# Two homes each for the tokens and the convolution, and VectorE's taps dealt out to several places of its queue

## The chip, the core and the metric

The kernel runs on one core of a Trainium2 chip. The metric is device time of one execution in microseconds, the median of several runs. The core has five engines with queues of their own: TensorE (PE in the profile; PEld is its weight load), VectorE (DVE), ScalarE (ACT), GpSimd (POOL) and SyncE (SP, which here only issues transfers). They meet through semaphores.

## The reference, cut to what matters

Four batches of 1024 tokens of 192 channels go through a token mixer, a causal attention with a second-order feature map, and a mixture of eight experts with a tridiagonal solve behind it. The change touches the first lines of the mixer:

```python
h = jnp.transpose(x, (0, 2, 1))
h = jax.lax.conv_general_dilated(h, w_dw, window_strides=(1,), padding='SAME', ...,
                                 feature_group_count=d) + b_dw[None, :, None]      # 7 taps, depthwise
h = jnp.einsum('od,bds->bos', w_pw[:, :, 0], h) + b_pw[None, :, None]              # pointwise
h = jax.nn.relu(h)
h = jax.lax.reduce_window(h, -jnp.inf, jax.lax.max, (1, 1, 2), (1, 1, 2), 'VALID') # 512 tokens left
y = jnp.real(jnp.fft.fft2(jnp.transpose(h, (0, 2, 1))))
return (y - mu) * jax.lax.rsqrt(var + EPS) * gamma + beta                          # then attention, experts
```

## The kernel before, in words

Channels lie on partitions while the mixer runs: a long chunk of 128 channels (chunk 0) and a short one of 64 (chunk 1), which is held twice so that it fills 128 partitions, the second copy two tokens on. A batch passes through `front` (pointwise product, pooling, channel transform, token transform, normalisation), `project` (queries, keys, values) and `attend`. The function `order` writes these stages in one order for all engines: front(0), project(0), front(1), attend(0), project(1), front(2), attend(1), project(2), front(3), attend(2), project(3), attend(3). Each engine's queue is written out by hand in that order; on TensorE `front(b)` is `pointwise(b)` and `transform(b)`, and the first ones stand in an order of their own. Within a queue nothing overtakes.

The depthwise convolution of a batch is seven taps, each a multiply-add of the shifted tokens `xin` with one weight per channel into `conv` (long chunk) or `conv_s` (short chunk). They are made in three ways. On VectorE `convolve(b)` is a chain of one `tensor_scalar` (L790) and six `scalar_tensor_tensor` (L793), with an empty marker instruction (L796) behind it that raises `conv_done`. On TensorE `sum_taps(b)` makes the short chunk of batches 0 and 1 as seven products with diagonal matrices `taps` (L1597), which ScalarE copies to `conv_s` (`copy_taps`, L716). On GpSimd `add_taps` makes half of batch 1's long chunk: six products with the weights (L578), one start (L581) and six additions (L586).

There is one home for the tokens (`xin`) and one for the convolution (`conv`, `conv_s`), so the load of batch b waits until the taps of b-1 have read the tokens (`load_x`, L471 to L477), and the taps of b wait until `pointwise(b-1)` has read the convolution. `keep_clock(n)` issues n products of zeros on TensorE (L1359), fills that nothing uses; `WARM_CONV` and `WARM_FOLD` count them around pointwise(0).

Other names: `pool(b)` is VectorE's pooling (L825 to L831), `untangle` (L850 on) takes up the token transform, `normalise` runs `layernorm` twice (L801 to L815, whose steps L806 to L813 work on 128x4 values), its last step raises `xn_ready` (L901), for which TensorE's transposes (L1473, L1476) wait; `sums(b, g)` (L863) adds up the attention of a third of the heads, and `turn_attended` (L1467) turns all three thirds; `divide` (L952, L955) follows it on VectorE. `sum_tiles` is L872 to L877, `count_keys` L884.

Of the kernel before, what the change touches and what calls it, by code (L numbers as in the profile page):

```python
# [5 lines left out]
P = 128  # L6
# [3 lines left out]
ALU = mybir.AluOpType  # L10
# [3 lines left out]
B, S, D = 4, 1024, 192  # L14
DC = D // 2
DL = D - 128
TAPS = 7
# [86 lines left out]
def build(nc, t):  # L104

    with ExitStack() as ctx:
# [66 lines left out]
        xin = w2[:, at:at + 2 * (S + 2 * HALO)].rearrange("p (c n) -> p c n", c=2)  # L173
# [6 lines left out]
        at += 4 * N  # L180
        assert at <= E * HC * D
# [23 lines left out]
        conv = wide[:, 0:S]  # L205
        conv_s = wide[:, S:S + N]
# [28 lines left out]
        x2_all = sb("x2_all", [P, TT, D])  # L235
        stats = sb("stats", [P, NT, 6])
# [98 lines left out]
        s_x = sem("x_loaded")  # L335
# [6 lines left out]
        zeroed, idle_zeroed = sem("buffers_zeroed"), sem("idle_operand_zeroed")  # L342
        conv_done = sem("conv_done")
        tap_weighted, tap_added = sem("tap_weighted_on_gpsimd"), sem("tap_added_on_gpsimd")
# [93 lines left out]
        WARM_START, WARM_CONV, WARM_FOLD = 26, 26, 20  # L438
# [27 lines left out]
        def _(sp):  # L466
# [3 lines left out]
            def load_x(b):  # L470
                if b > 0:  # L471
                    sp.wait_ge(tap_sums_done, min(b, 2))
                    sp.wait_ge(conv_done, 2 * b)
                sp.dma_start(xin[:, 0, HALO:HALO + S], t["x"][b, 0:P, :]).then_inc(s_x, 16)
                for h in range(2):
                    first = HALO - 2 * h
                    sp.dma_start(xin[rows_of(h), 1, first:first + S], t["x"][b, P:D, :]).then_inc(s_x, 16)  # L477

            load_x(0)
            for dst, name in FRONT:  # L480
                load(dst, name, s_wf)
            for dst, name in ATTN:
                load(dst, name, s_wa)
            load_x(1)
            def front(b):
                if 0 < b < B - 1:
                    load_x(b + 1)
# [70 lines left out]
        def _(pool):  # L558
            minus_one = pool.to_reg(-1.0)
            nc.gpsimd.memset(idle[:], 0.0).then_inc(idle_zeroed, 1)  # L560
            nc.gpsimd.memset(xin[:, :, 0:HALO - 2], 0.0).then_inc(pool_step, 1)
            nc.gpsimd.memset(xin[:, 0, HALO - 2:HALO], 0.0).then_inc(pool_step, 1)
            nc.gpsimd.memset(xin[:, :, HALO + S:], 0.0).then_inc(zeroed, 1)
            nc.gpsimd.memset(va[:], 0.0).then_inc(pool_step, 1)
            pool.wait_ge(pool_step, 3)
            nc.gpsimd.memset(va[:, :, :, HD:HD + 1], 1.0).then_inc(zeroed, 1)

            def front(b):
                if b == 0:
                    add_taps()  # L570

            def add_taps():
                half = slice(S // 2, S)
                weighted = probs[:, TAPS * P:TAPS * P + (TAPS - 1) * (S // 2)].rearrange("p (k n) -> p k n", k=TAPS - 1)
                pool.wait_ge(s_wc, 16 * len(CONV))
                pool.wait_ge(s_x, 96)
                for tap in range(1, TAPS):
                    nc.gpsimd.tensor_scalar(weighted[:, tap - 1, :], xin[:, 0, tap + S // 2:tap + S],  # L578
                                            wdw[:, 0, tap:tap + 1], None, ALU.mult).then_inc(tap_weighted, 1)
                pool.wait_ge(pw_done, 2)  # L580
                nc.gpsimd.tensor_scalar(conv[:, half], xin[:, 0, S // 2:S], wdw[:, 0, 0:1], vec2[:, 0, 0:1],  # L581
                                        ALU.mult, ALU.add).then_inc(tap_added, 1)
                for tap in range(1, TAPS):
                    pool.wait_ge(tap_weighted, tap)
                    pool.wait_ge(tap_added, tap)
                    nc.gpsimd.tensor_tensor(conv[:, half], conv[:, half], weighted[:, tap - 1, :], ALU.add  # L586
                                            ).then_inc(tap_added if tap < TAPS - 1 else conv_done, 1)
# [49 lines left out]
        def _(act):  # L637
# [35 lines left out]
            def project(b):  # L673
                if b == 0:
                    copy_taps(1)
# [1201 lines left out]
```

## Time and profile before

| what | us |
|---|---|
| median of 3 runs | 417.85 |
| lowest and highest run | 416.19, 421.58 |
| profiled execution, its own time | 414.12 |
| its span in the profile | 412.3 |
| PE busy | 366.2 (89%) |
| DVE busy | 278.0 (67%) |
| ACT busy | 147.3 (36%) |
| POOL busy | 107.2 (26%) |

The rows further down are all from the one profiled execution; the runs were timed without a profile. A busy share is an average over stages with different limits, so the stage is what is read: which wait ends last there. Times are counted from the start of the span.

### The profile page before, as it was taken

What the parts mean: (1) busy time and instruction counts of PE and PEld (TensorE: products, weight loads), DVE (VectorE), ACT (ScalarE), POOL (GpSimd) and SP (SyncE); (2) the same over time, 40 slices, a digit from 0 to 9 for tenths busy, and PEclk for the clock granted to TensorE, in tenths of its full rate; (3) what the DMA queues carried; (4) which work ended last, traced back from release to release, by engine and by line L of the source; (5) the groups of instructions that cost most, each with busy time, mean ns of one, the idle gap of its engine ahead of it and who ended that gap; (6) DMA issues with size and microseconds to landing.
All of it is one profiled execution on the core that took longest, in us unless ns stands there. A gap on an engine that the chain in (4) does not pass through costs nothing.

```text
span 412.3 us, 7861 instructions
## 1 busy us (share of the span) xinstructions
PE 366.2 (89%) x2744; PEld 262.1 (64%) x2745; DVE 278.0 (67%) x881; ACT 147.3 (36%) x291; POOL 107.2 (26%) x141
## 2 busy tenths in 40 slices
PE   7997799999989979999989987898899999997273
PEld 4483278447563655636764366797799888986251
DVE  6699998962589996893151896367456556556884
ACT  1001031973048521484435611643343334441000
POOL 2079100540016200162002324103443344422000
PEclk9999899999999999999977988879999999999555
DMA  8668301200000000004930002200411111113504
GB/s 259 234 193 309 102 2 34 70 4 2 0 2 2 1 2 0 2 2 172 350 102 29 2 14 98 81 2 32 166 49 54 45 45 49 51 45 57 173 2 153
DMA packets 21427, 30.77 MB, mean 75 GB/s; under 512 B 9732, under 2 KB 17860, under 8 KB 20884
## 3 DMA queue, kind: packets, MB, share of 16 engines
q1 hardware_dynamic: 17668, 24.22, 18.0%
q0 software_dynamic: 2208, 5.29, 4.4%
q10 hardware_dynamic: 1520, 0.86, 0.8%
q8 instruction: 18, 0.29, 0.3%
q14 instruction: 13, 0.11, 0.1%
HBM read 24.39 MB, written 5.96 MB: 74 GB/s over the span
## 4 chain that ended last, share of the span: by engine, by line
PE 65%; DVE 21%; ACT 4%; DMA 4%; issue 3%; DVEq 0%; POOL 0%; ACTq 0%; POOLq 0%
PE upper L1684 10%; PE ring L1670 6%; PE ring L1515 6%; PE upper L1533 5%; PE ring L1674 4%; DVE wide L793 3%; PE ring L1429 3%; PE upper L1590 2%; PE ring L1410 2%; PE upper L1359 2%; PE ring L1415 2%; PE upper L1515 2%; PE upper L1597 2%; PE ring L1435 2%; PE upper L1467 2%
## 5 line engine op out<-in xcount | busy, mean ns | idle before, releaser
L600 POOL TENSOR_SCALAR_AFFINE_SELECT probs<-probs 128x256 f32<-128x256 f32 (+1 forms) x54 | 28.2, 527 | 153.0 <-ACT probs L665 152.7
L744 ACT ACTIVATE probs<-ring,qk 128x128 f32<-128x128 f32 x138 | 38.2, 378 | 55.8 <-PE ring L1674 30.7
L1684 PE MATMUL upper<-w,probs 128*128 x276 | 51.7, 339 | 3.2 <-DVE probs L1157 1.8
L665 ACT ACTIVATE probs<-ring,ones 128x1024 f32<-128x1024 f32 (+1 forms) x45 | 43.9, 1014 | 19.4 <-PE ring L1515 19.3
L1684 PEld LDWEIGHTS upper<-w,probs 128*128 128x128 f32 x276 | 46.1, 196 | 5.3 <-issue 5.0
L1515 PE MATMUL ring<-qk 32*128 32x512 f32 (+3 forms) x276 | 43.3, 519 | 3.0 <-ACT probs L665 2.7
L616 POOL DMA_INDIRECT ffn_by_token<-probs,target x23 | 23.1, 1004 | 71.8 <-DVE probs L1165 64.6
L1670 PE MATMUL ring<-xsT,qk 128*128 128x128 f32 x276 | 37.0, 285 | 0.9 <-ACT xsT L736 0.9
L793 DVE SCALAR_TENSOR_TENSOR wide<-w,wdw,wide 128x1024 f32<-128x1024 f32 (+1 forms) x36 | 36.0, 1049 | 0.4
L1670 PEld LDWEIGHTS ring<-xsT,qk 128*128 128x128 f32 x276 | 34.1, 197 | 2.5 <-issue 1.3
L1515 PEld LDWEIGHTS ring<-qk 32*128 32x128 f32 x276 | 18.8, 194 | 24.7 <-ACT probs L665 14.4
L1157 DVE TENSOR_TENSOR probs<-upper,oT 128x192 f32<-128x192 f32 x23 | 8.2, 358 | 34.9 <-PE upper L1684 33.8
L608 POOL DMA_INDIRECT probs<-tokens,source x23 | 23.3, 1015 | 23.0 <-DVE source L1076 8.9
L1533 PE MATMUL upper<-probs,va 128*32 128x512 f32 (+3 forms) x240 | 26.0, 525 | 1.9 <-POOL probs L600 1.9
L1674 PE MATMUL ring<-xsT,qk 64*128 64x128 f32 x276 | 21.7, 290 | 0.0
L1359 PE MATMUL upper<-idle 128*128 128x256 bf16 x122 | 19.5, 328 | 1.2 <-POOL idle L560 1.2
L1141 DVE COPY qk<-w1a 128x768 f32 x23 | 12.9, 560 | 9.9 <-issue 9.2
L1674 PEld LDWEIGHTS ring<-xsT,qk 64*128 64x128 f32 x276 | 17.3, 188 | 2.9 <-issue 0.2
L1359 PEld LDWEIGHTS upper<-idle 128*128 128x128 bf16 x122 | 13.9, 118 | 6.7 <-issue 2.4
L1515 PE MATMUL upper<-qk 32*128 32x384 f32 (+2 forms) x108 | 16.2, 404 | 0.0
L1429 PE MATMUL ring<-xT,wqk 128*128 128x256 f32 x64 | 15.8, 390 | 0.0
L578 POOL TENSOR_SCALAR probs<-w,wdw 128x512 f32<-128x512 f32 x6 | 10.2, 1708 | 20.0 <-DMA w<-in_x 20.0
(345 smaller groups left out, 665.1 us busy)
## 6 DMA issues: line engine op xcount, KB each, us to landing
w<-in_w SPq DMA_DIRECT2D x1, 4608.0 KB, 15.6
w1a<-in_w1a SPq DMA_DIRECT2D x1, 3072.0 KB, 10.5
w<-in_x SPq DMA_DIRECT2D x4, 512.0 KB, 3.7
w<-in_x SPq DMA_DIRECT2D x8, 256.0 KB, 4.8
w1b<-in_w1b SPq DMA_DIRECT2D x1, 1536.0 KB, 14.0
tokens<-x_all SPq DMA_DIRECT2D x4, 384.0 KB, 8.7
x_all<-ffn_by_token SPq DMA_DIRECT2D x4, 384.0 KB, 4.5
wide<-scores_linear SPq DMA_DIRECT2D x1, 1024.0 KB, 4.6
```

The lines of the kernel that those rows point to most:

```text
L600: nc.gpsimd.affine_select(diag, diag, heads + [[1, P]], ALU.is_ge, minus_one, base=0, channel_multiplier=-1).then_inc(p_ready, 1)
L608: nc.gpsimd.indirect_dma_start(xs[i % 2], None, x2_dram[0:N * (B - 1 if i < SURE else B), :], bass.IndirectOffsetOnAxis(source[:, i:i + 1] ...
L665: nc.scalar.activation(squares(b, n), score_bank(b, n)[:, :, 0:unit_width(n)], ACT.Square, bias=ones[:, 0:1], scale=0.25).then_inc(sq_done, 1)
L744: nc.scalar.activation(hT[slot][:, c, :], ring[slot][:, c % 2, P * (c // 2):P * (c // 2) + P], ACT.Gelu_apprx_tanh, bias=b1_col[slot][:, c ...
L793: ins = nc.vector.scalar_tensor_tensor(dst, src, w, dst, ALU.mult, ALU.add)
L1359: nc.tensor.matmul(bank[:, 0:2 * P], idle[:, 0:P], idle[:], start=True, stop=True)
L1429: nc.tensor.matmul(out[:, h, 2 * P * i:2 * P * i + 2 * P], wqk[:, 0, 2 * r + i, :], xT_long[:, 2 * P * h:2 * P * h + 2 * P], start=(i == 0 ...
L1515: last = nc.tensor.matmul(bank[:, i, at:at + N - P * j], qk[rows, K_OF[g], P * j:P * j + P], qk[rows, Q_OF[g], P * j:N], start=True, stop= ...
L1533: last = nc.tensor.matmul(att[g % 2][QUAD * q:QUAD * q + QUAD, P * j:N], va[:, j, h, :], squares(b, u)[:, i, at:at + N - P * j], start=(j ...
L1670: nc.tensor.matmul(out[c], w1_wide[slot][:, P * c:P * c + P], xsT[slot][:, 0, :], start=(c < 2), stop=False)
L1674: last = nc.tensor.matmul(out[c], w1_pair[slot][rows, P * (c // 2):P * (c // 2) + P], xsT[slot][rows, 1, :], start=False, stop=(c >= HC - 2))
L1684: last = nc.tensor.matmul(att[2][:, 0:D], hT[slot][:, c, :], w2[:, bass.ds((e * HC + c) * D, D)], start=(c == 0), stop=(c == HC - 1))
```

## The change

The tokens get a second home, in the upper part of `x2_all`, whose use comes later, and the convolution a second one, `tail_conv`, behind the last table in `w2`. Batches 0 and 2 use the first homes, 1 and 3 the second; batch 1's tokens are loaded at the start, ahead of the two cosine tables. GpSimd makes no taps. Batch 1's long chunk is made by VectorE alone, batch 2's short chunk by diagonal products on TensorE into the bank `misc`. VectorE's chains are cut into pieces (`add_taps(b, c, some)`) that stand at several places of its queue; the last tap raises `conv_done` itself, and the marker is gone. On TensorE the taps of batch 1's short chunk are cut into pieces of 2, 2 and 3, `WARM_FOLD` is gone and `WARM_CONV` is 6.

```diff
-        conv = wide[:, 0:S]
-        conv_s = wide[:, S:S + N]
+        conv = [wide[:, 0:S], tail_conv[:, 0:S]]
+        conv_s = [wide[:, S:S + N], tail_conv[:, S:S + N]]
...
+        xin.append(x2_all[:].rearrange("p t d -> p (t d)")[:, TT * D - 2 * (S + 2 * HALO):]
+                   .rearrange("p (c n) -> p c n", c=2))
...
-        WARM_START, WARM_CONV, WARM_FOLD = 26, 26, 20
+        WARM_START, WARM_CONV = 26, 6
...
             def load_x(b):
-                if b > 0:
-                    sp.wait_ge(tap_sums_done, min(b, 2))
-                    sp.wait_ge(conv_done, 2 * b)
+                if b > 1:
+                    sp.wait_ge(tap_sums_done, b - 1)
+                    sp.wait_ge(conv_done, 2 * (b - 1))
+                home = xin[b % 2]
...
             load_x(0)
-            for dst, name in FRONT:
+            for dst, name in FRONT[0:2]:
+                load(dst, name, s_wf)
+            load_x(1)
+            for dst, name in FRONT[2:]:
                 load(dst, name, s_wf)
             for dst, name in ATTN:
                 load(dst, name, s_wa)
-            load_x(1)
+            load_x(2)
...
             def project(b):
                 if b == 0:
                     copy_taps(1)
+                    copy_taps(2)
...
-            def convolve(b, halves=(0, 1)):
...
+            def add_taps(b, c, some):
+
+                home = xin[b % 2]
+                dst = conv[b % 2] if c == 0 else in_pairs(conv_s[b % 2])
+                if some[0] == 0:
+                    dve.wait_ge(s_x[b], 48)
+                    if b > 1:
+                        dve.wait_ge(pw_done, 2 * b - 2)
+                for tap in some:
+                    src = home[:, 0, tap:tap + S] if c == 0 else of_parity(home[:, 1, tap:tap + S], 0)
+                    w = wdw[:, c, tap:tap + 1]
+                    if tap == 0:
+                        ins = nc.vector.tensor_scalar(dst, src, w, vec2[:, 0, c:c + 1], ALU.mult, ALU.add)
+                    else:
+                        st.settle()
+                        ins = nc.vector.scalar_tensor_tensor(dst, src, w, dst, ALU.mult, ALU.add)
+                    if tap < TAPS - 1:
                         st.mark(ins)
-                st.settle()
-                nc.vector.tensor_scalar(nz[:, 0:1], nz[:, 0:1], 1.0, None, ALU.mult).then_inc(conv_done, len(halves))
+                    else:
+                        ins.then_inc(conv_done, 2 if b < 3 else 1)
...
             def front(b):
+                if b == 0:
+                    add_taps(1, 0, range(0, 3))
+                if b == 2:
+                    add_taps(3, 0, range(3, 6))
                 pool(b)
                 if b == 0:
-                    convolve(1, (0,))
+                    add_taps(1, 0, range(3, TAPS))
+                    add_taps(2, 0, range(0, 1))
                 if b == 1:
                     sum_tiles(0)
-                    convolve(2)
+                    add_taps(2, 0, range(1, 5))
                     dve.wait_ge(s_wa, 16 * len(ATTN))
                     count_keys(0)
+                    add_taps(2, 0, range(5, TAPS))
...
                     sums(b - 1, 1)
                     if b == 2:
-                        convolve(3)
+                        add_taps(3, 1, range(0, 4))
                     sums(b - 1, 2)
...
                     sum_tiles(b)
+                    if b == 1:
+                        add_taps(3, 0, range(0, 3))
+                    if b == 2:
+                        add_taps(3, 0, range(6, TAPS))
+                        add_taps(3, 1, range(4, TAPS))
                     divide(b - 1)
...
             sum_taps(0)
             keep_clock(WARM_CONV)
+            pe.wait_ge(s_x[1], 48)
+            sum_taps(1, range(0, 2))
             pe.wait_ge(s_wf, 16 * len(FRONT))
             pointwise(0)
-            keep_clock(WARM_FOLD)
+            sum_taps(1, range(2, 4))
             transform(0)
-            pe.wait_ge(s_x, 96)
-            sum_taps(1)
-            pe.wait_ge(y_done, 1)
+            sum_taps(1, range(4, TAPS))
             keep_clock(8, misc)
             pointwise(1)
+            pe.wait_ge(s_x[2], 48)
+            sum_taps(2)
             pe.wait_ge(s_wa, 16 * len(ATTN))
             project(0)
```

In `project(0)` TensorE also waits, behind the transposes and ahead of its ten fills into `misc`, for ScalarE's third copy of taps.

VectorE between the convolution of batch 0 and the untangling of batch 0 (`w2` is the tile that holds `xin`, the tables and `tail_conv`; `x2_all` holds batch 1's tokens), before:

```order
L793 SCALAR_TENSOR_TENSOR wide<-w2,wdw,wide 128x1024 x6
L796 TENSOR_SCALAR nz<-nz 128x1
L825 TENSOR_REDUCE pooled<-ring0 128x2x256
...
L831 TENSOR_TENSOR w2<-pooled_s 64x128
L790 TENSOR_SCALAR wide<-w2,wdw,vec2 128x512
L793 SCALAR_TENSOR_TENSOR wide<-w2,wdw,wide 128x512 x6
L796 TENSOR_SCALAR nz<-nz 128x1
L850 COPY y<-ring1 128x2x97
```

The same place in the changed kernel:

```order
L783 SCALAR_TENSOR_TENSOR wide<-w2,wdw,wide 128x1024 x6
L780 TENSOR_SCALAR w2<-x2_all,wdw,vec2 128x1024
L783 SCALAR_TENSOR_TENSOR w2<-x2_all,wdw,w2 128x1024 x2
L816 TENSOR_REDUCE pooled<-ring0 128x2x256
...
L822 TENSOR_TENSOR w2<-pooled_s 64x128
L783 SCALAR_TENSOR_TENSOR w2<-x2_all,wdw,w2 128x1024 x4
L780 TENSOR_SCALAR wide<-w2,wdw,vec2 128x1024
L841 COPY y<-ring1 128x2x97
```

Three taps of batch 1 moved ahead of the pooling, four and the first of batch 2 stand behind it, all over 1024 columns; both markers are gone.

TensorE from the token transform of batch 0 to its transposes in project(0), before:

```order
L1415 MATMUL ring1<-gh,w2 128x95 x2
L1597 MATMUL upper<-w2,probs 128x512 x7
L1359 MATMUL upper<-idle 128x256 x8
L1373 MATMUL upper<-wide,wpw 128x512 x2
...
L1383 MATMUL upper<-wide,wpw 64x512 x2
L1473 MATMUL ring0<-ident,xn 128x128 x4
```

and in the changed kernel:

```order
L1417 MATMUL ring1<-gh,w2 128x95 x2
L1600 MATMUL upper<-x2_all,probs 128x512 x3
L1361 MATMUL upper<-idle 128x256 x8
L1375 MATMUL upper<-w2,wpw 128x512 x2
...
L1385 MATMUL upper<-w2,wpw 64x512 x2
L1600 MATMUL upper<-w2,probs 128x512 x7
L1476 MATMUL ring0<-ident,xn 128x128 x4
```

Three of batch 1's seven products are left at the first place, and seven of batch 2 are new between pointwise(1) and the transposes.

VectorE from the end of normalise(2) to the division of project(2), before:

```order
L863 TENSOR_TENSOR oT<-upper,prefT 128x512
L790 TENSOR_SCALAR wide<-w2,wdw,vec2 128x1024
L790 TENSOR_SCALAR wide<-w2,wdw,vec2 128x512
L793 SCALAR_TENSOR_TENSOR wide<-w2,wdw,wide 128x1024
...
L793 SCALAR_TENSOR_TENSOR wide<-w2,wdw,wide 128x512
L796 TENSOR_SCALAR nz<-nz 128x1
L863 TENSOR_TENSOR oT<-upper,prefT 128x512
...
L952 RECIPROCAL rden<-upper 128x48
```

and in the changed kernel:

```order
L854 TENSOR_TENSOR oT<-upper,prefT 128x512
L780 TENSOR_SCALAR w2<-x2_all,wdw,vec2 128x512
L783 SCALAR_TENSOR_TENSOR w2<-x2_all,wdw,w2 128x512 x3
L854 TENSOR_TENSOR oT<-upper,prefT 128x512
...
L783 SCALAR_TENSOR_TENSOR w2<-x2_all,wdw,w2 128x1024
L783 SCALAR_TENSOR_TENSOR w2<-x2_all,wdw,w2 128x512 x3
L954 RECIPROCAL rden<-upper 128x48
```

Of fourteen taps between the two sums four short ones are left; one long and three short ones stand behind the sums, ahead of the division, and six long ones stand at earlier places.

## Rows read from the trace of the kernel before

**Rows 1.** Chain of waits: start, length, engine, tile, line, count

```profile
41.11 1.19 DVE ny L813
...
49.17 0.17 DVE ny L813
...
138.13 11.54 DVE wide L793 x12
```

**Rows 2.** Timeline of VectorE, first batch: start, length, line, operation, count [idle before]

```profile
8.20 7.89 DVE L793 SCALAR_TENSOR_TENSOR wide<-w,wdw,wide 128x1024 f32<-128x1024 f32 x6
...
19.68 1.23 DVE L825 TENSOR_REDUCE pooled<-ring 128x512 f32<-128x1024 f32 x1 [3.34 <-PE ring L1377]
...
24.30 0.29 DVE L831 TENSOR_TENSOR w<-pooled_s 64x128 f32<-64x128 f32 x1
...
33.13 1.14 DVE L801 BATCH_NORM_STATS2 stats<-y 128x6 f32<-128x192 f32 x4
...
42.33 1.25 DVE L815 TENSOR_SCALAR y<-y,mv,ny 128x192 f32<-128x192 f32 x4
...
45.59 1.14 DVE L801 BATCH_NORM_STATS2 stats<-h_all 128x6 f32<-128x192 f32 x4
...
49.37 1.25 DVE L815 TENSOR_SCALAR xn<-h_all,mv,ny 128x192 f32<-128x192 f32 x4
```

**Rows 3.** Timeline of GpSimd, taps of batch 1

```profile
22.71 10.16 POOL L578 TENSOR_SCALAR probs<-w,wdw 128x512 f32<-128x512 f32 x6 [19.95 <-DMA w<-in_x]
...
33.89 8.38 POOL L586 TENSOR_TENSOR wide<-wide,probs 128x512 f32<-128x512 f32 x6
```

**Rows 4.** Timeline of TensorE, first batch

```profile
16.61 1.96 PE L1373 MATMUL ring<-wide,wpw 128*128 128x512 f32 x4
...
21.62 2.36 PE L1359 MATMUL upper<-idle 128*128 128x256 bf16 x20
...
25.00 0.35 PE L1399 MATMUL ring<-dft_c,pooled_s 64*128 64x97 f32 x1
...
31.05 6.50 PE L1597 MATMUL upper<-w,probs 128*128 128x512 f32 x14
...
37.38 1.03 PE L1359 MATMUL upper<-idle 128*128 128x256 bf16 x8
...
42.42 2.78 PE L1373 MATMUL upper<-wide,wpw 128*128 128x512 f32 x4 [4.00 <-POOL wide L586]
...
50.95 0.63 PE L1473 MATMUL ring<-ident,xn 128*128 128x128 f32 x4 [1.78 <-DVE nz L901]
```

**Rows 5.** Timeline of TensorE, attend(1) and project(2)

```profile
138.96 0.86 PE L1533 MATMUL upper<-w,va 128*32 128x256 f32 x16
...
150.61 1.53 PE L1467 MATMUL upper<-ident,oT 128*128 128x128 f32 x12 [2.47 <-DVE oT L863]
```

**Rows 6.** Groups by form, taps on VectorE: count | busy us, mean ns

```profile
L793 DVE SCALAR_TENSOR_TENSOR wide<-w,wdw,wide 128x1024 f32<-128x1024 f32 x18 | 23.4, 1300 | 0.2
L793 DVE SCALAR_TENSOR_TENSOR wide<-w,wdw,wide 128x512 f32<-128x512 f32 x18 | 14.4, 798 | 0.2
...
L790 DVE TENSOR_SCALAR wide<-w,wdw,vec 128x1024 f32<-128x1024 f32 x3 | 2.4, 808 | 0.1
```

**Rows 7.** Timeline of VectorE, project(1) and pool(2)

```profile
101.49 0.46 DVE L952 RECIPROCAL rden<-upper 128x48 f32<-128x48 f32 x1 [7.43 <-PE upper L1467]
...
107.47 1.23 DVE L825 TENSOR_REDUCE pooled<-ring 128x512 f32<-128x1024 f32 x1 [4.32 <-PE ring L1377]
```

**Rows 8.** Sine table: its issue on SyncE, and KB and us to landing

```profile
4.00 0.43 SPq L468 DMA_DIRECT2D w<-in_sin_n x1
...
w<-in_sin_n SPq DMA_DIRECT2D x1, 512.0 KB, 6.7
```

**Rows 9.** Stretches: us, busy us of PE, PEld, DVE, ACT, POOL, granted clock, DMA share, GB/s

```profile
42.00:51.00 9.00, 6.81 (x17) 1.69 (x18) 8.38 (x32) 0.00 (x0) 0.27 (x1) 0.81 0.36 117
...
150.00:172.00 22.00, 20.39 (x140) 13.95 (x140) 15.93 (x53) 3.06 (x6) 0.00 (x0) 1.00 0.00 1
```

More of the change, by code:

```diff
@@ L332, in build @@
         sc_dram = dram("scores_linear", (B * N,))
-        s_x = sem("x_loaded")
+        s_x = [sem(f"x_loaded{b}") for b in range(B)]
         s_wc = sem("conv_weights_loaded")
@@ L560, in _ @@
             nc.gpsimd.memset(idle[:], 0.0).then_inc(idle_zeroed, 1)
-            nc.gpsimd.memset(xin[:, :, 0:HALO - 2], 0.0).then_inc(pool_step, 1)
-            nc.gpsimd.memset(xin[:, 0, HALO - 2:HALO], 0.0).then_inc(pool_step, 1)
-            nc.gpsimd.memset(xin[:, :, HALO + S:], 0.0).then_inc(zeroed, 1)
+            for home in xin:
+                nc.gpsimd.memset(home[:, :, 0:HALO - 2], 0.0).then_inc(margins_zeroed, 1)
+                nc.gpsimd.memset(home[:, 0, HALO - 2:HALO], 0.0).then_inc(margins_zeroed, 1)
+                nc.gpsimd.memset(home[:, :, HALO + S:], 0.0).then_inc(margins_zeroed, 1)
             nc.gpsimd.memset(va[:], 0.0).then_inc(pool_step, 1)
-            pool.wait_ge(pool_step, 3)
+            pool.wait_ge(pool_step, 1)
             nc.gpsimd.memset(va[:, :, :, HD:HD + 1], 1.0).then_inc(zeroed, 1)
             def front(b):
[L569 to L587, printed above, removed]
+                pass
             def project(b):
@@ L1132, in _ @@
                                     ).then_inc(taps_ready, 1)
-            dve.wait_ge(zeroed, 1)
-            dve.wait_ge(pool_step, 2)
-            convolve(0)
+            dve.wait_ge(margins_zeroed, 6)
+            add_taps(0, 0, range(TAPS))
             order(front, project, attend)
@@ L1593, in logits, with sum_taps @@
                 last.then_inc(lg_done, 1)
-            def sum_taps(b):
-                for tap in range(TAPS):
-                    last = nc.tensor.matmul(att[b], taps[:, tap, :], of_parity(xin[:, 1, tap:tap + S], 0),
+            def sum_taps(b, some=range(TAPS)):
+                for tap in some:
+                    last = nc.tensor.matmul(misc if b == 2 else att[b], taps[:, tap, :],
+                                            of_parity(xin[b % 2][:, 1, tap:tap + S], 0),
                                             start=(tap == 0), stop=(tap == TAPS - 1))
-                last.then_inc(tap_sums_done, 1)
+                if some[-1] == TAPS - 1:
+                    last.then_inc(tap_sums_done, 1)
             pe.wait_ge(idle_zeroed, 1)
             keep_clock(WARM_START)
-            pe.wait_ge(s_x, 48)
-            pe.wait_ge(zeroed, 1)
-            pe.wait_ge(pool_step, 2)
+            pe.wait_ge(s_x[0], 48)
+            pe.wait_ge(margins_zeroed, 6)
             pe.wait_ge(taps_ready, 1)
```

54 lines of the change are left out of this document (21 added, 33 removed).

## The prediction

> **What bounds the kernel now.** I read the chain of waits first, then the timelines of VectorE, GpSimd and TensorE at the two places where that chain leaves TensorE, then the table of groups by form. In the chain the reader is to see one instruction at two prices, L813 on 128x4 values at 1.19 us and then at 0.17, in the two normalisations of batch 0, and 11.54 us of taps near 138 us [rows 1].
>
> The first place. The first normalisation lasts from 33.13 to the start of its last step at 42.33, 9.20 us; the second, the same instructions, takes 3.78 (45.59 to 49.37) [rows 2]. What differs is GpSimd, whose six additions for batch 1 run from 33.89 to 42.27 [rows 3]. So VectorE loses 5.4 us there. TensorE meanwhile ends batch 1's diagonal products, fills with eight idle products, stands 4.00 us for GpSimd's half of the convolution and then runs pointwise(1), slowly; its transposes of batch 0 begin at 50.95, as soon as VectorE has normalised [rows 4].
>
> The second place. In project(2) TensorE stands 2.47 us for VectorE's last attention sums (L863), which queue behind all of convolve(3) [rows 5]. The values that these sums need were done at 138.96 + 0.86 = 139.8 [rows 5].
>
> **The change, first place.** Five steps.
>
> (1) The marker instruction behind the taps goes. The last tap of batch 0 ends at 16.09, and the first product of pointwise(0) starts at 16.61, behind the marker and two signals [rows 2, 4]. Now the tap itself signals; I take 0.25 of the 0.5: 16.4. TensorE is ready by then: of 26 fills ahead of it 20 go, at 0.13 each (eight in 1.03 [rows 4]) 2.6, and two taps of batch 1's short chunk come, at 0.9 each (seven from 31.05 to 37.38 [rows 4]) 1.8. This needs batch 1's tokens by 14.6 and the front weights by 16.4; both are bounded below.
>
> (2) VectorE does three taps of batch 1 ahead of pool(0). A tap on 1024 columns takes 1.31 (six in 7.89 [rows 2]), the first of a chain, of another form, 0.81 [rows 6]. 16.1 + 0.8 + 2.6 = 19.5, and pool(0) starts at 19.68 now [rows 2]: hidden, 0.1 early. pool(0) ends at 24.59 [rows 2], then at 24.5. TensorE gives 20 fills (2.36, from 21.62) for two taps (1.8); the channel transform then waits for pool(0) and not for fills, and its product L1399 goes from 25.00 to some 24.7 [rows 4]. So the token transform ends at 30.7, where its successor starts at 31.05 now [rows 4].
>
> (3) VectorE's other four taps and the first of batch 2: 4 x 1.31 + 0.8 = 6.1, from 24.5 until 30.6, just ahead of the transform's end. The first normalisation then takes 3.8 instead of 9.2. From 33.13 - 0.3 = 32.8: 36.6; plus 3.3 for scaling (42.33 to 45.59), 3.8 for the second, 1.6 to the transposes (49.37 to 50.95) [rows 2, 4]: 45.3.
>
> (4) TensorE's own road to the same transposes: from 30.7 three taps (2.7) and eight fills (1.0), 34.4; ScalarE's copy of the products lies beside the fills. pointwise(1) at the full clock takes what pointwise(0) took, 5.0 (16.61 to the fills at 21.62 [rows 4]), 39.4. Then all seven taps of batch 2's short chunk, new work, 6.3: 45.8. That is later than VectorE's 45.3, so these products become the bound by half a microsecond. The transposes go from 50.95 to 45.8: **5.1 us**. ScalarE's third copy sits ahead of its copy of the transposes and makes that some 0.3 late; ten fills, 1.3, stand behind the transposes on TensorE, so it costs nothing. With a cover shorter than that it would cost its 0.3.
>
> (5) The taps that move into later waits must fit them. Batch 2's other six, 7.9, stand where its chain of twelve stood, which in batch 3 takes 11.54 [rows 1]: it fits. Batch 3's first three, 0.8 + 2.6 = 3.4, go into a wait of 7.43; the next three, 3.9, into one of 4.32 [rows 7]: it fits by 0.4. If it did not, pool(2) and all behind it would come that much later.
>
> **Second place.** Ahead of the last sums now stand four short taps instead of fourteen. A short tap takes 0.8 [rows 6], so 3.2 from some 136.6, 139.8: with the values. The other four of the last batch (1.3 + 3 x 0.8 = 3.7) stand behind sum_tiles(2), done by about 146, ahead of the attention's transposes. TensorE's stand of 2.47, from 148.1 on [rows 5], goes whole, since the sums are then long done. What is late next is TensorE's own order. **2.5 us**.
>
> Sum: 5.1 + 2.5 = 7.6. Everything behind is the same program, shifted. The span goes from 412.3 to 404.7, the profiled execution from 414.1 to 406.5. That one lies 3.7 below the median of the runs shown (417.85); taken off the median: **410.2**, 1.8% less.
>
> **Loads, bounded.** Batch 1's megabyte now stands ahead of the two cosine tables. The last of these is issued at 4.00 and lands 6.7 later, at 10.7 [rows 8]. The same megabyte today takes at most 6.6, from the end of batch 0's taps, 16.09, to GpSimd's start on it at 22.71 [rows 2, 3]. So the tables land between 10.7 and 17.3, 0.9 too late at the worst; I take nothing, since the 6.6 holds a latency that is paid once. Batch 1 itself lands ahead of the tables.
> The Trainium skill (DMA: Bandwidth & Descriptors, Queues, rings and completion order) states that descriptors of one ring are consumed in ring order. By that the tables would bear the whole megabyte, the 17.3 end and a gain of 6.7; no row places it between the ends, and the 0.9 stays in the range.
>
> **Rivals.**
> *More than 2%.* Behind the stand of 4.00 us, the first four products of pointwise(1) took 2.78 where those of pointwise(0) took 1.96 [rows 4]; the stretch from 42 to 51 had a granted clock of 0.81, a mixture of 2.4 and 1.2 GHz [rows 9]. That cost is hidden today. The stand in project(2) [rows 5] could do the same in other executions, and there it would lie on the path. Such a fall costs at least those 0.8, at most 2.0 for a pointwise of 5.0 in the same proportion; I take 1.6. The change removes both stands: gain 9.2, time 408.6. Against it: the stretch from 150 to 172, behind the second stand, has a granted clock of 1.00 [rows 9].
> The Trainium skill (TensorE: Matmul & The Clock Gate, HAM oscillation) says that idle gaps drop the clock, which is warmed up anew behind them. The first stand agrees, the second not.
>
> *The normalisation stays slow.* If something else than GpSimd stretches it, the loads of the expert weights for one, the first place gives 0.3 and the sum is 2.8: 415.1. Against it: batch 0's taps, under the first loads, took 1.31 each, and the mean of all is 1.30 [rows 2, 6].
>
> *Slower.* TensorE's queue now holds a wait for batch 1's tokens ahead of pointwise(0), and everything stands behind it. If these landed when they do now, 22.7 [rows 3], two taps more would put pointwise(0) at 24.5 instead of 16.4: 8.1 lost against 7.6 won, 418.4. It costs from a landing past 14.6 on, and the gain is gone at 22.2. Against it: they are issued at about 4 and not 16, behind the first batch and two small tables. For a loss over 2% they would have to land past 30.
>
> **How the numbers follow.** The forecast's case, gain 6.7 to 8.2: 0.62. More: 0.21. Slow normalisation, or part of the front lost: 0.13. Late tokens: 0.04. About 2% (8.4 us) is what a measurement of this kernel can tell; the runs before differ by 5.4 among themselves, so 0.16 of the forecast's 0.62 may read as over 2%. Faster 0.37, within 0.60, slower 0.03. Range: from 405.5 (9.2 won and a median 3 lower, as the runs before allow) to 414.2 (half of the gain lost).
>
> **What would show it.** Right: no GpSimd work ahead of the first selects; every 128x4 step of batch 0's normalisations near 0.17; pointwise(1) from about 34.4 at the full clock; seven diagonal products directly ahead of the transposes, these at 45.8; no stand of TensorE in project(2). Wrong: pointwise(0) later than 16.5 (loads); taps that end behind what VectorE waited for (a cover too short); steps of 1.2 us in the first normalisation; transposes that wait for VectorE.

## The result and the profile after

The changed kernel takes 404.58 us (median of four executions, 401.64 to 408.70) against 417.31 of the kernel before, a ratio of 0.970 with a 95% interval of 0.963 to 0.976: 3% faster, where 410.2 had been predicted, and 0.9 below the low end of the range. Repeated beside the kernel before on two other chips it took 405.25 against 416.66 and 407.29 against 419.37 (experiments 1 and 10). Medians count all executions, while ratios with an interval compare only those within 1.5% of the fastest of their kernel, so for kernels that spread wider the two can disagree. The profiled execution took 401.64 (span 399.8), 12.5 less than the one before.

The two places are as forecast. VectorE's timeline of the first batch [rows 1, 2]: the first normalisation goes from 32.77 to 36.54, 3.77 where it was 9.20, and its 128x4 steps take 0.16 to 0.17.

```profile
32.77 1.14 DVE L792 BATCH_NORM_STATS2 stats<-y 128x6 f32<-128x192 f32 x4
...
35.16 0.16 DVE L804 SCALAR_TENSOR_TENSOR ny<-nz,ny 128x4 f32<-128x4 f32 x1
...
36.54 1.25 DVE L806 TENSOR_SCALAR y<-y,mv,ny 128x192 f32<-128x192 f32 x4
...
44.87 0.15 DVE L892 COPY nz<-xn 128x1 f32<-128x1 f32 x1
```

GpSimd's last work before the attention's selects is a memset at 2.69; the 10.16 and 8.38 of [rows 3] are gone. TensorE's timeline, same stretch and then project(2) [rows 4, 5]:

```profile
16.54 1.96 PE L1375 MATMUL ring<-wide,wpw 128*128 128x512 f32 x4
...
34.35 2.07 PE L1375 MATMUL upper<-w,wpw 128*128 128x512 f32 x4
...
39.46 6.57 PE L1600 MATMUL upper<-w,probs 128*128 128x512 f32 x14
45.87 0.60 PE L1476 MATMUL ring<-ident,xn 128*128 128x128 f32 x4
...
142.10 0.92 PE L1489 MATMUL ring<-wv,xT 64*128 64x192 f32 x8
142.95 1.53 PE L1470 MATMUL upper<-ident,oT 128*128 128x128 f32 x12
```

The transposes of batch 0 come at 45.87 (50.95 before: 5.08), directly behind the seven new products, a microsecond after VectorE was done at 44.87. Those of project(2) follow their predecessor without a stand, at 142.95 (150.61 before): 7.66 in all, where 7.6 had been forecast. The clock of 42 to 51 us, 0.81 in [rows 9], is whole:

```profile
42.00:51.00 9.00, 9.00 (x48) 5.28 (x47) 8.45 (x28) 1.45 (x3) 0.00 (x0) 1.00 0.38 98
```

The other 4.8 lie behind, where the same program runs. There the experts start: GpSimd gathers a tile of tokens for an expert, a slot; TensorE turns it, and multiplies it by the expert's first matrix (up products) and second (down products). TensorE's timeline in the kernel before (first slot's transposes, first and third group of up products; L1590 are the last logits, which choose the experts, L1684 a down product):

```profile
254.47 0.30 PE L1660 MATMUL upper<-ident,probs 128*128 128x128 f32 x1 [1.78 <-DMA probs<-tokens,source]
...
255.44 2.90 PE L1670 MATMUL ring<-xsT,qk 128*128 128x128 f32 x12 [0.31 <-ACT xsT L736]
...
265.11 3.38 PE L1590 MATMUL upper<-wgm,x2T 96*128 96x9 f32 x16 [1.33 <-ACT x2T L727]
268.34 4.08 PE L1684 MATMUL upper<-w,probs 128*128 x12
...
272.62 1.58 PE L1670 MATMUL ring<-xsT,qk 128*128 128x128 f32 x12
```

The same rows after:

```profile
245.07 0.30 PE L1666 MATMUL upper<-ident,probs 128*128 128x128 f32 x1 [0.44 <-DMA probs<-tokens,source]
...
246.42 1.50 PE L1676 MATMUL ring<-xsT,qk 128*128 128x128 f32 x12
...
254.57 1.95 PE L1593 MATMUL upper<-wgm,x2T 96*128 96x9 f32 x16 [1.32 <-ACT x2T L721]
256.38 3.10 PE L1690 MATMUL upper<-w,probs 128*128 x12
...
259.98 2.04 PE L1676 MATMUL ring<-xsT,qk 128*128 128x128 f32 x12
```

From the first up products to the third group: 17.18 before, 13.56 after. Before, TensorE stands 1.78 for the first gathered slot, and then the up products, the logits and the down products take up to twice as long. The stretches (columns of [rows 9]) say why, first before, then after:

```profile
255.00:258.40 3.40, 3.08 (x16) 2.77 (x14) 2.98 (x18) 0.57 (x2) 1.90 (x2) 0.52 0.13 39
...
265.50:272.00 6.50, 6.50 (x26) 6.50 (x26) 1.24 (x7) 2.87 (x4) 0.00 (x0) 0.50 0.01 3
```

```profile
246.00:250.00 4.00, 3.82 (x37) 3.61 (x38) 3.55 (x21) 1.50 (x2) 1.88 (x2) 1.00 0.23 69
...
257.50:260.90 3.40, 3.40 (x15) 3.40 (x14) 1.43 (x7) 1.54 (x3) 0.00 (x0) 0.50 0.00 0
```

The kernel before runs there at 1.2 GHz for some ten microseconds, the changed one for some three; a stretch at 1.2 instead of 2.4 GHz is called a fall of the clock here. And the gather of the kernel before is slower: issued at 249.73, used at 254.47, 4.74; after, 241.52 to 245.07, 3.55 (GpSimd's timeline, before and after).

```profile
249.73 1.58 POOL L608 DMA_INDIRECT probs<-tokens,source  x1 [8.86 <-DVE source L1076]
```

```profile
241.52 1.59 POOL L600 DMA_INDIRECT probs<-tokens,source  x1 [7.36 <-DVE source L1078]
```

What goes with the delay stands in the transfers. In the kernel before, 47 of its 48 packets (q0) run from 252.0 to 252.95; then comes an 8 KB transfer of instructions (q14), and behind it the last, small packet, and the next slot's gather:

```profile
DMA packets 7, 0.03 MB, mean 82 GB/s; under 512 B 1, under 2 KB 1, under 8 KB 6
## 3 DMA queue, kind: packets, MB, share of 16 engines
q0 software_dynamic: 6, 0.02, 19.3%
q14 instruction: 1, 0.01, 5.5%
```

That is the view of 252.95 to 253.3. The changed kernel has such a transfer at the end of its gather too; this is the view of 244.37 to 244.8, behind the 40 packets from 243.8 on:

```profile
DMA packets 9, 0.01 MB, mean 29 GB/s; under 512 B 7, under 2 KB 7, under 8 KB 8
## 3 DMA queue, kind: packets, MB, share of 16 engines
q14 instruction: 1, 0.01, 5.5%
q0 software_dynamic: 8, 0.00, 3.2%
```

By the packets' times the difference is finer. In the kernel before the gather's last packet starts at 253.26, as the transfer (252.96 to 253.27) ends, and TensorE starts 1.2 behind it; in the changed one it starts at 244.54, inside the transfer (244.38 to 244.76), and TensorE 0.5 behind it. The same holds for the other four traces of the kernel before that are unedited in this part (1.2 in each), and for five more of the changed kernel and its variants (0.5 to 0.6).

So two theories: **A**, falls of TensorE's clock come by chance, differently in each execution; **B**, the change itself shortens the part behind, by taking that transfer out of the gather's way, and with it TensorE's stand and the clock fall. A third, **C**, joined later: TensorE's pauses in the two changed places bring falls behind them.

### The profile page after: what moved, and what is told of

It reads as the page before. It is cut to its first block, busy times and chain, and to the rows that moved or that the text cites. A ratio compares the mean times of both kernels' runs of the same rounds, so it can differ in the third digit from the quotient of the medians.

```text
span 399.8 us, 7781 instructions
## 1 busy us (share of the span) xinstructions
PE 362.6 (91%) x2718; PEld 256.7 (64%) x2719; DVE 269.9 (68%) x872; ACT 147.6 (37%) x292; POOL 88.8 (22%) x131
## 4 chain that ended last, share of the span: by engine, by line
PE 79%; DVE 8%; ACT 5%; DMA 4%; issue 3%; POOL 1%; ACTq 0%; DVEq 0%; POOLq 0%
PE upper L1690 11%; PE ring L1518 8%; PE upper L1536 7%; PE ring L1676 7%; PE upper L1600 5%; PE ring L1680 4%; PE ring L1432 4%; PE upper L1518 3%; PE ring L1438 2%; PE ring L1412 2%; PE upper L1593 2%; ACT probs L657 2%; PE ring L1417 2%; ACT probs L738 1%; PE ring L1486 1%
## 5 line engine op out<-in xcount | busy, mean ns | idle before, releaser
L592 POOL TENSOR_SCALAR_AFFINE_SELECT probs<-probs 128x256 f32<-128x256 f32 (+1 forms) x54 | 29.0, 541 | 184.7 <-ACT probs L657 184.4
L1690 PE MATMUL upper<-w,probs 128*128 x276 | 50.7, 334 | 3.3 <-DVE probs L1159 1.7
L1690 PEld LDWEIGHTS upper<-w,probs 128*128 128x128 f32 x276 | 45.0, 192 | 5.4 <-issue 5.2
L1676 PE MATMUL ring<-xsT,qk 128*128 128x128 f32 x276 | 36.0, 281 | 0.6 <-ACT xsT L730 0.6
L783 DVE SCALAR_TENSOR_TENSOR w<-x_all,wdw,w 128x1024 f32<-128x1024 f32 (+1 forms) x18 | 20.4, 1140 | 0.6
L1680 PEld LDWEIGHTS ring<-xsT,qk 64*128 64x128 f32 x276 | 17.2, 187 | 2.8
L783 DVE SCALAR_TENSOR_TENSOR wide<-w,wdw,wide 128x1024 f32<-128x1024 f32 x12 | 15.4, 1282 | 0.5
L1361 PE MATMUL upper<-idle 128*128 128x256 bf16 x82 | 14.5, 347 | 1.2 <-POOL idle L569 1.2
L1600 PE MATMUL upper<-w,probs 128*128 128x512 f32 x28 | 13.1, 618 | 1.7 <-DVE probs L1133 1.7
```

The source lines that it names most:

```text
L592: nc.gpsimd.affine_select(diag, diag, heads + [[1, P]], ALU.is_ge, minus_one, base=0, channel_multiplier=-1).then_inc(p_ready, 1)
L783: ins = nc.vector.scalar_tensor_tensor(dst, src, w, dst, ALU.mult, ALU.add)
L1600: last = nc.tensor.matmul(misc if b == 2 else att[b], taps[:, tap, :], of_parity(xin[b % 2][:, 1, tap:tap + S], 0), start=(tap == 0), stop ...
L1676: nc.tensor.matmul(out[c], w1_wide[slot][:, P * c:P * c + P], xsT[slot][:, 0, :], start=(c < 2), stop=False)
L1680: last = nc.tensor.matmul(out[c], w1_pair[slot][rows, P * (c // 2):P * (c // 2) + P], xsT[slot][rows, 1, :], start=False, stop=(c >= HC - 2))
L1690: last = nc.tensor.matmul(att[2][:, 0:D], hT[slot][:, c, :], w2[:, bass.ds((e * HC + c) * D, D)], start=(c == 0), stop=(c == HC - 1))
```

## Experiments

All times in us. "First up to third" and "gather" are measured as above, "the stage" from the first logits product (207.6 before, 200.0 after) to the third up group: 65.0 before, 60.0 after.

**1. The changed kernel again** (no edit).

> The changed kernel once more, unedited, for more runs. Theory A: 7.6 us come from the change as forecast (5.1 ahead of the transposes of batch 0, 2.5 in project(2)); the other 4.9 of the profiled execution are TensorE's clock behind 211 us of the kernel before (cold stretches at the logits and at the first expert tiles, and a first gather that landed 1.2 us sooner), which an execution of either kernel may have or not. Then the runs fall into groups, one near 402 with a mean granted clock of 0.946 and one near 407 with 0.928. Rival B: the change itself shortens the part behind, so all runs lie near 402 with the high clock.

Median 405.25 against 416.66, ratio 0.974 (0.967 to 0.980). The seven executions spread from 402.4 to 410.3 and form no two groups. In the trace the clock falls at other places (9 to 12, 63 to 70, 124 to 128), and the logits start at 206.9, not 200.0; yet gather 3.55, first up to third 14.0. So chance moves an execution by 7, in the part ahead, and the experts' start keeps its length: by this trace A holds for the spread, not for the difference.

**2. GpSimd beside the normalisation.**

```diff
+                    pool.wait_ge(y_done, 1)
+                    for k in range(6):
...
+                        nc.gpsimd.tensor_tensor(area[:, 0, :], area[:, 0, :], area[:, (k + 1) % 6, :], ALU.add
...
```

Nothing uses these sums of 128x512 values; ScalarE waits for them ahead of attend(0).

> The changed kernel with six additions of 128x512 on GpSimd that nothing uses, started when batch 0 is untangled; ScalarE waits for them ahead of attend(0). Theory: GpSimd's additions stretch the normalisation's small steps: 1.2 us for one in two instead of 0.17, the first normalisation 9 us instead of 3.8, the transposes of batch 0 at 50 to 51 us instead of 45.9, and the whole 4.5 to 5 us slower. Rival: loads stretched it, so the steps stay at 0.17 and the time stays that of the changed kernel.

410.63, ratio to the kernel before 0.991 (0.986 to 0.996): 5.4 above experiment 1. VectorE's timeline (the additions run from 34.29 to 42.75):

```profile
36.45 1.14 DVE L801 BATCH_NORM_STATS2 stats<-y 128x6 f32<-128x192 f32 x4
...
38.04 0.91 DVE L806 TENSOR_SCALAR nx<-mv 128x4 f32<-128x4 f32 x1
...
39.18 1.11 DVE L811 TENSOR_TENSOR nz<-ny 128x4 f32<-128x4 f32 x1
40.32 0.16 DVE L812 SCALAR_TENSOR_TENSOR nz<-nz,nx 128x4 f32<-128x4 f32 x1
40.52 1.13 DVE L813 SCALAR_TENSOR_TENSOR ny<-nz,ny 128x4 f32<-128x4 f32 x1
...
43.60 1.25 DVE L815 TENSOR_SCALAR y<-y,mv,ny 128x192 f32<-128x192 f32 x4
```

Of the seven 128x4 steps beside the additions four take 0.9 to 1.1, and the normalisation takes 7.15 instead of 3.77. That GpSimd's work stretches it is shown, and the prediction's rival "the normalisation stays slow" falls. The 3.4 are not all of the 5.4: TensorE stands 3.49 for VectorE in this trace, and a fall of the clock lies about that stand's end (51 to 58). The statistics, with one input, kept their 1.14. The Trainium skill (SBUF — State Buffer, Who interferes with whom) has a VectorE instruction with two SBUF inputs contend with a GpSimd instruction that reads SBUF, and one with a single input not, unless it is of a kind, TENSOR_SCALAR among them, that can take both ports; these rows agree, and a TENSOR_SCALAR on 128x4 took 0.91 here.

**3. Second place undone**: all fourteen taps of batch 3 again between the head sums.

```diff
...
-    add_taps(3, 1, range(0, 4))
+    add_taps(3, 0, range(TAPS))
+    add_taps(3, 1, range(TAPS))
...
```

> The changed kernel with its second place undone: all 14 taps of batch 3 stand again between the head sums of batch 1. The sum by terms (the second place is worth 2.5): project(2)'s transposes some 3 later, at about 145.5 to 146, and the kernel 2.5 to 3 above the changed kernel's 405, so about 408. Theory C (TensorE's pauses in the two places of the kernel before also bring falls of its clock behind them, which the profiled execution before did not show at a costly place): 3.5 to 6 above it, 408.5 to 411, with a mean granted clock lower by 0.005 or more than the changed kernel's 0.935.

411.29, ratio to the kernel before on that chip 0.979 (0.970 to 0.988): 4 to 6 above the changed kernel on other chips. Its trace:

```profile
148.37 1.53 PE L1464 MATMUL upper<-ident,oT 128*128 128x128 f32 x12 [2.96 <-DVE oT L854]
```

5.4 later than in the changed kernel; 1.9 of that was there at project(1) (88.4 against 86.5, behind a clock fall near 63). The rest, 3.5, is the place: more than 2.5, since here the two chains of taps follow each other and take 14.4 (13.1 in the kernel before). The time lies where C had it, but the mean clock, 0.932, is not lower by 0.005, and the trace has no fall behind the stand: C is not needed here, nor excluded.

**4. TensorE's pauses filled in the kernel before**, those of batch 0 and, in another kernel, the stand of project(2).

```diff
-    keep_clock(8, misc)
+    keep_clock(34, misc)
     pointwise(1)
+    keep_clock(12, misc)
```

> The kernel before, with 26 more idle products ahead of pointwise(1) and 12 behind it, so that TensorE has no pause between 38 and 51 us; VectorE's and GpSimd's work is unchanged and the transposes of batch 0 still come at about 51. Sum by terms: TensorE did not decide there, so the same time within 1 (416 to 417), and a mean clock higher by at most 0.004 (3.4 us at half clock out of 412). Theory C: 2 to 3 faster than the kernel before on the same chip, at a clock higher by 0.006 to 0.01, because the fall that the pause brings lies at a costly place in most executions.

```diff
+    if b == 2:
+        keep_clock(16, misc)
     turn_attended(b - 1)
```

> The kernel before, with 16 idle products (2.06 us at full clock) in TensorE's stand of 2.47 ahead of project(2)'s transposes; the stand's end, set by VectorE, is unchanged. Sum by terms: the same time within 0.5 as the kernel before on the same chip. Theory C (a fall of the clock behind this stand, as the prediction's rival had it): 1 to 2 faster, with a clock higher by 0.004 or more.

415.96 and 418.77 against 418.97; ratios 0.999 (0.994 to 1.005) and 0.989 (0.984 to 0.995). In each, the median and the ratio disagree: the first gains 3.0 in the median only, the second in the ratio only. Nor did the first close its pause: TensorE still stands 2.71 ahead of pointwise(1), whose first four products take 2.99, with a fall from 45 to 48. C is not settled by them. A fall between 41 and 58 is in all eleven traces of the kernel before and its variants, and of the changed kernel's nine only in experiment 2's, where GpSimd brought the stand back; so at the first place the traces bear C out, and what the fall costs there is not shown. For the second place the traces are plainer: from project(1)'s start to the logits the kernel before takes 116.0, twice, without a fall (91.6 to 207.6, and in the first kernel here 92.7 to 208.7), the changed one 113.5; 2.5 and no more. Falls in this stretch are common in both kernels and lengthen it to between 117.3 and 118.9, and to between 115.1 and 116.7.

**5. Fills at the experts' start**, in both kernels.

```diff
  output(B - 1)
+ keep_clock(12, ring[1][:, 0, :])        # ahead of the first slot
...
+ keep_clock(10, att[2])                  # ahead of the last batch's logits
```

> The kernel before, with 12 idle products on TensorE ahead of the first expert tiles and 10 ahead of the last batch's logits, places where TensorE waits 1.8 and 1.3 us. Theory A: the clock holds in the stretch from 255 to 272 us, worth 2 to 4 us: about 414 in the median, and no change to anything ahead. Rival B: the clock there is not what differs; the fills cost nothing to 1 us, 417 to 418.

> The changed kernel with the same fills. Theory A: the group near 407 disappears or moves to 403 to 404; runs from 401.5 to 404. Rival B: as the changed kernel, or up to 1 us slower.

413.25 against 416.66, ratio 1.000 (0.995 to 1.005), and 405.04, ratio 0.980 (0.973 to 0.986). By the medians the fills take 3.4 off the one and nothing off the other, and between them stay 8.2, near the forecast 7.6; by the ratio they take nothing off the first either. Traces: first up to third 14.1 and 12.4, though the gather takes 4.34 and, in this trace of the changed kernel too, 4.66.

**6. The kernel before, two more traces.**

> The kernel before once more, for its trace. Theory A (falls of the clock come at chance places): other low stretches than in the first profile outside of 43 to 47 and of the logits; the experts' start, which took 17.2 from the first up to the second, comes back to about 14 as in the four other profiles. Theory B (the change shortens the part behind 205 us by itself): again 17 there, and 165 or more from the first logits' start to the last down product, against 161 in the changed kernel.

> The kernel before, for a third trace of it. Theory B: the transfer of instructions in the middle of the first gather again, 4.6 from issue to landing, and 17.2 from the first up product to the third; a low clock somewhere from 41 to 57 behind the pause of batch 0, with the transposes at 51 to 52.5.

418.51 and 424.01. Gather 4.75 and 4.55, first up to third 17.2 and 17.3. All five traces of the kernel before with this part unedited (with those of experiment 4) have 17.2 or 17.3, while their logits start between 207.6 and 217.5. That speaks against A here: this part is as long in each, whatever lies ahead.

**7. The transfer of instructions moved**: twenty tiny VectorE instructions, in a wait, in both kernels.

```diff
+ for _ in range(20):
+     st.then(nc.vector.memset(nz[:, 0:1], 0.0))
  divide(b - 1)                           # b == 1
```

> The kernel before, with 20 tiny VectorE instructions in VectorE's wait of 7.43 ahead of divide(0), so that the 8 KB transfer of instructions that ran in the middle of the first gather (252.96 to 253.27 in the trace of before) comes earlier. Theory B (the part behind is slower in the kernel before because that transfer holds up the first gather, TensorE then stands 1.8 instead of 0.4, and its clock falls): the gather lands some 3.4 to 3.6 after its issue, not 4.6; from the first up product to the third 14 or less, not 17.2; the kernel 3 to 4 faster than the kernel before on the same chip. Theory A (chance): no change.

> The changed kernel, with the same 20 tiny VectorE instructions ahead of divide(0), in the wait of 4.07 there. Theory B: its gather was already undisturbed, so the same time as the changed kernel within 0.7 (405 to 406), unless the transfer now meets another step; this is the control for the 20 instructions' own cost.

In the kernel before the transfer now begins at 252.52 and ends ahead of the gather's packets, all 48 of which run undisturbed from 253.67:

```profile
DMA packets 48, 0.13 MB, mean 146 GB/s; under 512 B 16, under 2 KB 16, under 8 KB 48
## 3 DMA queue, kind: packets, MB, share of 16 engines
q0 software_dynamic: 48, 0.13, 43.1%
```

Gather 3.07, TensorE has no stand ahead of the first slot (1.03 ahead of the second), first up to third is 14.0, and the clock is whole behind the gather, with one fall left further on, as in the changed kernel:

```profile
256.00:260.00 4.00, 3.72 (x36) 3.51 (x37) 3.55 (x21) 1.40 (x2) 1.89 (x2) 1.00 0.22 66
...
267.30:270.50 3.20, 3.20 (x13) 3.20 (x12) 1.07 (x6) 1.74 (x3) 0.00 (x0) 0.50 0.03 5
```

The median is 415.14 against 418.84, ratio 0.998 (0.993 to 1.004); the control 406.42 (gather 3.76, first up to third 14.0). That the transfer, where it stands, delays the first slot and brings the stand and the falls is shown; its worth in the whole time is not, by this run. Not shown either is that the change moves it, as B has it: in six traces of the changed kernel and its variants it begins 0.4 to 0.6 behind the gather's first packet, in the five of the kernel before 0.6 to 0.9. Why the last packet is ahead of it in the one and behind it in the other stays open.

**8. One fill, or both repairs.** The kernel before with the fill ahead of the first slot alone, twice, and with the edits of 4 and 7 together.

> The kernel before, with 12 idle products (1.5 us) in TensorE's stand ahead of the first slot alone, the gather as late as before. Theory B: the clock fall behind the stand goes, though not the 1.2 of the late gather itself: 2.5 to 3.5 faster than the kernel before on the same chip. If the second fill of the earlier run, ahead of the last batch's logits, made its gain: no change here.

> The kernel before with the 12 idle products ahead of the first slot once more, for a second trace: its one trace had no fall at the experts' start, yet its six executions had the same mean clock as the kernel before. Theory B: from the first up product to the third 14 again. If falls only come elsewhere: 17 in this one, or more low stretches ahead of the logits than the 13.6 us of its first trace.

> The kernel before with both repairs together: the 20 tiny VectorE instructions that move the transfer of instructions off the first gather, and the 38 idle products in TensorE's pauses of batch 0. If the part of the gain that the prediction had not counted is the gather with its clock fall and the fall behind the first pause: 3.5 to 5 faster than the kernel before on the same chip (about 414), with a mean clock near the changed kernel's 0.9345. If falls of the clock only come elsewhere instead: 0 to 2 faster, at an unchanged clock.

420.05, 412.87 (one execution) and 420.44, against 418.84 and 416.59 for the two medians: not the 2.5 to 5 faster of B, and for the first and third the ratios are 1.013 (1.005 to 1.020) and 1.016 (1.005 to 1.026). First up to third 14.1, 14.1 and 13.5, as B has it; in the first two the gather is as late as before (4.65 and 4.35), so most of the stage's difference is the clock behind the stand, not the late gather itself. The third's trace reaches the logits at 217.4, as the second one of experiment 6 did (217.5): what this execution lost, it lost ahead of the repair at the experts' start.

**9. A late gather in the changed kernel**: one GpSimd memset ahead of it, then two.

> The changed kernel, with a GpSimd memset of some 1.0 ahead of the first gather, so that both slots land as late as in the kernel before. Theory B: TensorE stands some 1.4 ahead of the first slot, its clock falls behind that, and the kernel is 3 to 4.5 slower than the changed kernel's 405.25 (about 409). Theory A, or a gather whose delay costs itself alone: 0 to 1 slower (406).

> The changed kernel with two GpSimd memsets (some 1.4 and 0.7) ahead of the first gather; the single one of the run before had been hidden behind GpSimd's own start of 0.9. Both slots should land about 1.2 later. Theory B: TensorE stands 1.6 or more ahead of the first slot, its clock falls behind that, from the first up product to the third 17, and the kernel 3 to 5 slower than the changed kernel's 405.5 (29 executions so far, its near copies included). A delay that costs itself alone: 1.2 slower, 406.7, from the first up product to the third 14.

The single memset hid behind GpSimd's own start and changed nothing (405.57). With two, 407.65 (ratio to the kernel before 0.988, 0.980 to 0.996), and TensorE stands:

```profile
248.07 0.30 PE L1671 MATMUL upper<-ident,probs 128*128 128x128 f32 x1 [2.01 <-DMA probs<-tokens,source]
...
249.59 2.68 PE L1681 MATMUL ring<-xsT,qk 128*128 128x128 f32 x12
...
258.92 1.95 PE L1598 MATMUL upper<-wgm,x2T 96*128 96x9 f32 x16 [1.33 <-ACT x2T L726]
...
263.12 1.58 PE L1681 MATMUL ring<-xsT,qk 128*128 128x128 f32 x12
```

The up products slow down behind the stand, as in the kernel before, but the logits (1.95) do not, and first up to third is 13.5. A late gather brings the first fall, not the second. What it costs is not shown: the median is 0.4 to 2.4 above those of the changed kernel, which ran on other chips, and in the trace the stage takes 60.8, within the 59.0 to 61.9 of the changed kernel's traces. B's 3 to 5, and its 17 from first up to third, missed.

**10. The three kernels side by side.**

> The kernel before with both fills (ahead of the first slot and ahead of the last batch's logits) beside the changed kernel and the kernel before on one chip. If the experts' start makes 4 of the gain in every execution: about 4 faster than the kernel before and 7.5 to 8.5 slower than the changed kernel. If the falls of the clock that it takes away come back elsewhere: 0 to 2 faster than the kernel before, 10 to 12 slower than the changed kernel.

> The changed kernel a third time, on the chip of the run beside it: 405 to 406, 11 to 12.5 below the kernel before. Its trace: the transposes of batch 0 at 45.5 to 48, the first gather 3.4 to 3.6 from issue to landing, and 14 or less from the first up product to the third.

Before 419.37, before with fills 413.51 (ratio 0.991, 0.987 to 0.996), changed 407.29 (0.976, 0.971 to 0.982). The way of 12.1 is cut into 5.9 and 6.2. With experiment 5: by the medians the fills are worth 3.4 to 5.9, the rest 6.2 to 8.2, with the forecast 7.6 among them; by the ratios the fills are worth nothing to 0.9%. No kernel tried is clearly faster than the changed one: with fills it gave 405.04 beside its own 405.25.

What the whole times leave open, the traces show by stretches. Means in us, of the traces in which nothing was edited that bears on the stretch (their number behind them):

| stretch | kernel before | changed | difference |
|---|---|---|---|
| start to project(1) | 94.9 (9) | 88.6 (8) | 6.3 |
| project(1) to the logits | 117.7 (8) | 115.3 (7) | 2.3 |
| the stage | 64.6 (5) | 60.2 (5) | 4.4 |
| third up group to the end | 140.1 (11) | 139.8 (9) | 0.3 |

The six traces of the kernel before with a repair at the experts' start have 60.2 in the stage, too (58.9 to 60.9, without one 63.8 to 65.0). Ahead of it executions of one kernel differ by up to 7 in the first stretch and by 3 in the second, which hides a repair of 4.4 among six or twelve whole times.

## Why the prediction was wrong

**First place: right.** Each of its five steps came within 0.3: pointwise(0) 16.54 (16.4), pointwise(1) 34.35 (34.4) at the full clock, the seven products 39.46 (39.4), the transposes 45.87 (45.8), with TensorE as the bound. The loads cost nothing: the sine table, issued at 5.80, lands 8.8 later, at 14.6, inside the bounds of 10.7 and 17.3 and ahead of pointwise(0). That is 3.9 later than before, and not the 6.6 that the prediction worked out from ring order. Undone through GpSimd the place is worth 5.4, of which 3.4 stand in the normalisation. Over all traces the first stretch gained 6.3 and not 5.1; its spread of 7 does not let the 1.2 between them be told from chance.

**Second place: right.** The stand went, 2.5; the displaced taps fit their covers, the tightest by 0.49 where 0.4 had been forecast [rows 7]:

```profile
102.35 1.23 DVE L816 TENSOR_REDUCE pooled<-ring 128x512 f32<-128x1024 f32 x1 [0.49 <-PE ring L1379]
```

**The failed step is "Everything behind is the same program, shifted".** It counted the part behind at nothing; the profiled pair has 4.8 there, and the stage alone 4.4 in the mean of the traces. In the pair 3.6 of it lie between the first and the third up group, and 0.8 between the gather's issue and the first up product (5.71 before, 4.90 after). The instructions are the same, but not what runs beside them: in the kernel before a transfer of instructions ended as the first gather's last packet started, TensorE stood 1.8, and its clock fell twice in what follows. With the transfer moved away by twenty more VectorE instructions ahead (experiment 7), or with TensorE's stand filled (experiments 5 and 8), the stage is as short as in the changed kernel. That the change, too, spares the gather by its other number of instructions is argued and not shown. The sum's own terms held: 7.66 in the profiled pair for 7.6.

**The rival "more than 2%" had the kind of cause, a clock fall behind a stand, at the wrong place.** It took a fall at project(2) that the change removes, at 1.6. Falls between project(1) and the logits do cost about that, 1.3 to 2.9 in the kernel before, but the changed kernel has them as well, and the stretch gives 2.3 to 2.5 with or without them. So its 408.6, nearer to the measured time than the forecast, was nearer by luck. The stand that mattered was 100 us further on, in a stage that the prediction did not take up: its rows of stretches end at 172, while the trace of the kernel before had a low clock there to ask about:

```profile
247.00:268.00 21.00, 17.00 (x125) 14.55 (x124) 10.43 (x43) 8.66 (x20) 5.55 (x5) 0.86 0.29 91
```

**Left open.** That the repaired stage is 4.4 shorter is seen in all six traces with a repair. That the whole kernel gains as much shows in the medians with both fills (3.4 and 5.9) but not with single repairs (3.7 less, then 1.2 and 3.9 more); the ratios give 0 and 0.9% with both fills and no gain with single repairs. Between executions of one kernel the falls ahead of the logits move the time by up to 10, and six executions do not average that out. What decides the second fall, absent in experiment 9, was not found, nor why TensorE starts 1.2 behind the gather's last packet where the transfer stands ahead of that packet, and 0.5 where it does not.

## What to carry to other kernels

Unchanged code behind an edit is not unchanged in time: a stage with a gather and short waits of TensorE is worth a look at its clock before it is written off as "shifted". Where a kernel has stands of 1 to 2 us ahead of dense products, a few idle products in the stand are a cheap test of whether the clock costs anything there. And when medians of six to twelve executions disagree with traces, compare the one stage across traces.

## What was not expected of the hardware

A transfer of 8 KB of instructions takes 0.3 to 0.5, and a gather of 48 packets whose last packet came behind it took 4.74 from issue to use, against 3.55 with that packet ahead of the transfer's end; twenty tiny instructions on VectorE, 150 us ahead, move it away (3.07). A GpSimd memset of 1.06 ahead of a gather cost nothing, since the gather's own start, 0.9 behind its signal, shrank to 0.17, and its way from issue to use from 3.55 to 3.13.
